# Heavy VectorE pieces placed in steps without row maxima, directions read from PSUM, values in products of 256 columns

### Which function is being tuned?

```python
h = layernorm(x)                       # pre-norm (no weights)
qkv = h @ qkv_w.T + qkv_b              # 16 query heads, 4 key/value heads of 64
scores = einsum('bqhd,bkhd->bhqk', xq * scale, repeat(xk))
x1 = x + einsum('bhqk,bkhd->bqhd', softmax(scores), repeat(xv)) @ o_w.T + o_b
# cross attention: 16 heads of 16, 64 context rows
x2 = n1 + bout + softmax(q2 @ k2.T * 0.25 + mask) @ v2 @ Wout    # n1 from layernorm(x1)
# routed part, on n2 = layernorm(x2)
cluster_idx = argmax(calibrate(n2 @ cluster_sigs.T)); tile_idx = argmax of the gates in it
comp = tanh(gelu(n2 @ cw1 + cb1) @ cw2 + cb2)
hh   = relu(einsum('ni,nig->ng', comp, w1[tile_idx]) + b1[tile_idx])
mag  = einsum('ng,ngo->no', hh, w2[tile_idx]) + b2[tile_idx]
y    = layernorm(n2 + mag * directions[tile_idx] * output_scale) * gamma + beta
# the output adds y to the residual
```

### Which lines change?

Pieces of work get a new phase, ROOM: LATE, but only in steps where the maxima's turn is ScalarE's. Statistics, the cross softmax, the picking of the first maximum and the final sum move to it; several steps are placed EARLY that were LATE, and ALONE is gone. The values' projection is made in pieces of two row tiles with all 256 columns, in place of four row tiles with 128; values get three buffers. The table lookup by one-hot product is split into the small columns and the directions; the directions are read by VectorE straight from PSUM, where ScalarE had copied them to SBUF. The cross weights lie in the place of the transposed norms, x has statistics buffers of its own, and one step more stands between `pick_one` and its transposes.

```diff
 def x_prep(plan, t):
-    yield LATE
+    yield ROOM
     plan.put("x_stats", t)
-    yield LATE
+    yield EARLY
     plan.put("x_rstd", t)
...
-def v_projection(plan, b, half, c):
-    plan.put_in_bank("v_proj", b, half, c)
-    yield LATE
-    plan.put("v_split", b, half, c)
+def v_projection(plan, b, c, pair):
+    plan.put_in_bank("v_proj", b, c, pair)
+    yield LATE
+    plan.put("v_split", b, c, pair)
...
-    yield LATE
+    yield ROOM
     plan.put("first_max", j, which)
...
         if n != count:
-            yield LATE
+            yield ROOM if n < count else LATE
...
-        yield ALONE if n >= 2 and n % 2 == 0 and n < count else EARLY
+        yield EARLY
...
     plan.put("pick_one", j)
+    yield LATE
     yield EARLY
     plan.put_in_bank("pickT", j)
     yield LATE
     plan.put("pickT_ev", j)
     yield EARLY
+    plan.put_in_bank("gathered", j)
+    yield LATE
+    plan.put("gathered_ev", j)
+    yield LATE
+    plan.put("spline", j)
+    yield LATE
+    plan.put("mag", j)
+    yield EARLY
     for pair in range(nt // 2):
-        for i in range(2 * pair, 2 * pair + 2):
-            plan.put_in_bank("gathered", j, i)
-        yield LATE
-        for i in range(2 * pair, 2 * pair + 2):
-            plan.put("gathered_ev", j, i)
-        yield EARLY if pair < nt // 2 - 1 else LATE
-    plan.put("spline", j)
-    yield LATE
-    plan.put("mag", j)
-    for pair in range(nt // 2):
+        plan.put_in_bank("directions", j, pair)
+        yield LATE if pair else ROOM
         plan.put("y", j, pair)
-        yield LATE
+        if pair < nt // 2 - 1:
+            plan.put("y_stats", j, pair)
+            yield EARLY
+    yield ROOM
+    plan.put("y_stats", j, nt // 2 - 1)
     plan.put("stats", j, 3)
-    yield LATE
+    yield EARLY
     plan.put("rstd", j, 3)
...
+        room = (step + MAX_AHEAD) % 2 == 0
+        filled = not background.go_on(0, LATE) and room and background.go_on(0, ROOM)
+        preps.go_on(0, LATE) or room and not filled and preps.go_on(0, ROOM)
...
-                for i in range(NT):
-                    done = three_products(
-                        ps[:, i * n:(i + 1) * n], lambda a, kc, i=i: buf[:, a, kc, i * P:(i + 1) * P],
-                        lambda a, kc: wv_hl[:, a, kc, half * n:(half + 1) * n])
+                for i in range(2):
+                    rows = slice((2 * pair + i) * P, (2 * pair + i + 1) * P)
+                    done = three_products(ps[:, i * n:(i + 1) * n], lambda a, kc: buf[:, a, kc, rows], lambda a, kc: wv_hl[:, a, kc, :])
...
+            def directions(j, pair):
+                pe.wait_ge(*freed("directions", j, pair))
+                for i in range(2):
+                    tile = 2 * pair + i
+                    done = tensor.matmul(bank("directions", j, pair)[:, i * D:(i + 1) * D], spaces[j].pickT[:, tile * P:(tile + 1) * P],
+                                         table[:, SMALL:SMALL + D], start=True, stop=True)
+                done.then_inc(S["directions"])
...
-                        out=space.b[:, i, :], in0=space.directions[:, i, :], scalar=space.mag[:, i:i + 1],
+                        out=space.b[:, i, :], in0=bank("directions", j, pair)[:, i % 2 * D:(i % 2 + 1) * D], scalar=space.mag[:, i:i + 1],
                         in1=space.b[:, i, :], op0=ALU.mult, op1=ALU.add).then_inc(S["y"])
```

More of the change, by code:

```diff
@@ L34 @@
 R_SOFTPLUS_0 = 1.442695041
-EARLY_R, EARLY, LATE, ALONE = "early float32r", "early", "late", "alone"
+EARLY_R, EARLY, LATE, ROOM = "early float32r", "early", "late", "late, where VectorE has room"
 COLUMNS = [("q_bias", PAIRS), ("k_bias", KV // 2), ("bq2", KC), ("bk2", KC), ("scaling", 1), ("cb1", 1)]
@@ L103 @@
     "k_proj": {"k_proj": 1}, "k_split": {"k_full": 2}, "k_high": {"k_high": 1}, "k_low": {"k_low": 1},
-    "v_proj": {"v_proj": 1}, "v_split": {"v_all": 1},
+    "v_proj": {"v_proj": 1}, "v_split": {"v_all": 2},
     "q_proj": {"q_proj": 1}, "q_split": {"q_high": 1, "q_low": 1},
@@ L125 @@
     "pickT": {"pickT": 1}, "pickT_ev": {"pickT_done": 1}, "gathered": {"gathered": 1},
-    "gathered_ev": {"small": 1, "directions": 1}, "spline": {"spline": 4}, "mag": {"mag": 4},
-    "y": {"y": 2, "bn_stats": 2}, "gamma": {"gamma": 1}, "beta": {"beta": 1}, "x3": {"x3": 1},
+    "gathered_ev": {"small": 1}, "directions": {"directions": 1}, "spline": {"spline": 4}, "mag": {"mag": 4},
+    "y": {"y": 2}, "y_stats": {"bn_stats": 2}, "gamma": {"gamma": 1}, "beta": {"beta": 1}, "x3": {"x3": 1},
 }
@@ L137 @@
     "route": ("route_done", "route_ev", 0), "compress": ("gelu", "gelu", 0), "comp": ("tanh", "tanh_a", 1),
-    "pickT": ("pickT_done", "pickT_ev", 0), "gathered": ("directions", "gathered_ev", 0),
+    "pickT": ("pickT_done", "pickT_ev", 0), "gathered": ("small", "gathered_ev", 0), "directions": ("y", "y", 0),
 }
@@ L498, in work_at_steps @@
     period = PAIRS * KT
-    for make, half, first in ((v_projection, 0, -3), (k_projection, 1, 2), (v_projection, 1, 6)):
-        for c in range(PER_BATCH):
-            at_step(first + c, "preps", make, 0, half, c)
+    for n in range(PER_BATCH * NT // 2):
+        at_step(n - 3, "preps", v_projection, 0, *divmod(n, 2))
+    for c in range(PER_BATCH):
+        at_step(2 + c, "preps", k_projection, 0, 1, c)
     at_step(KT, "background", setup)
@@ L507, in work_at_steps @@
         last = start + (PER_BATCH - 1) * period
+        for n in range(PER_BATCH * NT // 2):
+            at_step(last + 5 * KT + 2 + 2 * n, "preps", v_projection, b + 1, *divmod(n, 2))
         for half in range(2):
@@ L532, in attention @@
             lanes[lane].add(make(plan, *args), EARLY_R if make in (k_projection, v_projection) else EARLY)
-        crowded = units.go_on_all(EARLY_R)
+        units.go_on_all(EARLY_R)
         prepared = preps.go_on(0, EARLY_R)
[L536 to L539, removed]
+        units.go_on_all(EARLY)
+        if not prepared:
+            preps.go_on(0, EARLY)
+        if not prepared:
+            background.go_on(0, EARLY)
         u, kt = unit_at(-PV_BEHIND)
@@ L546, in attention @@
         units.go_on_all(LATE)
-        preps.go_on(0, LATE)
-        background.go_on(0, LATE)
+        room = (step + MAX_AHEAD) % 2 == 0
+        filled = not background.go_on(0, LATE) and room and background.go_on(0, ROOM)
+        preps.go_on(0, LATE) or room and not filled and preps.go_on(0, ROOM)
         u, kt = unit_at(0)
@@ L591, in __init__ @@
         self.d = new("buf_d", KC * cols)
-        self.weights = [new(f"weights{i}", HB * SC) for i in range(2)]
         self.row_stat = new("row_stat", 3, HB)
@@ L599, in __init__ @@
         self.small = new("small", nt, SMALL)
+        each = HB * SC
+        places = [self.c[:, :, :].rearrange("p a b -> p (a b)")[:, i * each:(i + 1) * each] for i in range(nt // 2)]
+        self.weights = places if nt == NT else [*places, new("weights", each)]
         words = nt * CL * 8
@@ L608, in __init__ @@
         self.mag = new("mag", nt)
+        norms = Statistics(nt, new)
+        self.stats, self.moments, self.rstd = norms.stats, norms.moments, norms.rstd
+class Statistics:
+    def __init__(self, nt, new):
+        self.nt = nt
         self.stats = new("stats", nt, 6)
@@ L612, in __init__ @@
         self.rstd = new("rstd", 2, nt)
-        self.directions = self.d[:, :].rearrange("p (i d) -> p i d", i=nt)
 class Waits:
@@ L704, in build @@
         k_chain = sb("k_chain", [P, 2, 2, KV // 2, SEQ], F32R)
-        v_all = sb("v_all", [P, KT, KV * HD])
+        values = [sb(f"values{i}", [P, KT, KV // 2 * HD]) for i in range(3)]
         q_high = [sb(f"q_high{i}", [P, CH], F32R) for i in range(3)]
@@ L713, in build @@
         prob_sum = [sb(f"prob_sum{i}", [P, CH]) for i in range(2)]
-        inv_sum = sb("inv_sum", [P, CH])
+        inv_sum = prob_sum[0]
         raw_out = sb("raw_out", [P, CH])
@@ L732, in build @@
         main = Workspace(NT, 0, sb)
+        of_x = Statistics(NT, lambda name, *shape: sb(f"x_{name}", [P, *shape]))
         def flat(buffer):
@@ L739, in build @@
         regions = [flat(buffer) for buffer in (
-            main.a, main.b, main.c, main.d, main.p2T, x_in, v_all, *main.weights, *probs)]
+            main.a, main.b, main.c, main.d, main.p2T, x_in, *values, *probs)]
         def carve(name, shape):
@@ L774, in k_diff, with values_of @@
             return x_words[:, (1 - c) * CH:(2 - c) * CH]
+        def values_of(b, half):
+            return values[(2 * b + half) % 3]
         def rows_and_place(head, g):
@@ L933, in k_proj, with v_proj @@
                                lambda a, kc: buf[:, a, kc, :]).then_inc(S["k_proj"])
[L935 to L938, removed]
+            def v_proj(b, c, pair):
+                t, n = b * PER_BATCH + c, KV * HD
+                buf, ps = xT[t % 3], bank("v_proj", b, c, pair)
+                pe.wait_ge(*freed("v_proj", b, c, pair))
                 pe.wait_ge(*after("xT_low", "x_split", t, KC - 1))
                 pe.wait_ge(*after("weights_low", "split_v"))
```

(74 more changed lines are left out.)

1 line of the change is left out of this document (removed).

### What does the profiler show before the change?

How to read it: one execution, slowest core, us unless ns; L and a number is a source line. 1 busy time by engine, 2 the same in 40 slices (tenths; PEclk the granted TensorE clock), 3 DMA queues, 4 the chain that set the end, 5 groups by cost and what they waited for, 6 DMA issues and landing times.

```text
span 1958.0 us, 27868 instructions
## 1 busy us (share of the span) xinstructions
PE 1796.9 (92%) x9300; PEld 877.3 (45%) x9300; DVE 1149.0 (59%) x2720; ACT 1176.6 (60%) x1641; POOL 935.3 (48%) x870
## 2 busy tenths in 40 slices
PE   4999999997999899998899989999899989999873
PEld 2644454453644445454454435445364444444341
DVE  5365546656367664745558565665646666575554
ACT  3367746664576765666556665666556666666533
POOL 2334535544545454554635454554454555455622
PEclk7799999998999999999999999999899999999985
DMA  5100000100200000010200000010020000000000
GB/s 157 44 10 3 1 12 1 27 7 1 65 12 1 1 13 11 1 34 1 65 2 12 1 1 23 1 27 7 1 55 1 2 1 23 1 1 1 22 1 11
DMA packets 96608, 32.33 MB, mean 17 GB/s; under 512 B 76304, under 2 KB 90704, under 8 KB 96464
## 3 DMA queue, kind: packets, MB, share of 16 engines
q1 hardware_dynamic: 96464, 30.56, 7.5%
HBM read 13.48 MB, written 4.19 MB: 9 GB/s over the span
## 4 chain that ended last, share of the span: by engine, by line
PE 72%; DVE 12%; ACT 7%; issue 5%; POOL 4%; DMA 0%; POOLq 0%; ACTq 0%; DVEq 0%; SPq 0%
PE attended L1004 20%; PE key_scores L984 18%; PE misc L912 7%; PE misc L1044 5%; PE max_scores L962 5%; PE misc L1068 3%; PE misc L1014 3%; DVE relu L1523 2%; ACT relu L1258 2%; ACT probs L1267 2%; PE misc L1089 2%; PE misc L1100 1%; PE misc L1059 1%; PE misc L917 1%; DVE running_sum L1543 1%
## 5 line engine op out<-in xcount | busy, mean ns | idle before, releaser
L1267 ACT ACTIVATE probs<-key_scores 128x1024 f32<-128x1024 f32 x512 | 524.7, 1025 | 503.9 <-PE key_scores L984 394.9
L1824 POOL TENSOR_TENSOR prob_sum<-prob_sum,probs 128x512 f32<-128x512 f32 x384 | 492.9, 1284 | 208.9 <-ACT probs L1267 183.1
L1004 PE MATMUL attended<-probs,v_all 128*64 128x512 f32 x2048 | 564.7, 624 | 0.1
L1523 DVE CUSTOM_DVE_ANT_0 relu<-max_scores,relu 128x512 f32<-128x512 f32 x512 | 332.7, 687 | 312.7 <-PE max_scores L962 311.1
L984 PE MATMUL key_scores<-q_high,k_chain 64*128 64x512 f32 x2048 | 463.6, 449 | 8.8 <-ACT probs L1267 7.9
L984 PEld LDWEIGHTS key_scores<-q_high,k_chain 64*128 64x128 f32 x2048 | 194.5, 186 | 456.2 <-issue 241.6
L1258 ACT ACTIVATE relu<-max_scores 128x1024 f32<-128x1024 f32 x256 | 261.6, 1022 | 47.9 <-PE max_scores L962 47.8
L1543 DVE TENSOR_TENSOR running_sum<-running_sum,probs 128x512 f32<-128x512 f32 x384 | 266.2, 693 | 14.1 <-ACT probs L1267 4.4
L962 PE MATMUL max_scores<-k_max,q_high 64*128 64x512 f32 x1024 | 216.6, 419 | 50.7 <-DVE row_max L1523 43.9
L1820 POOL TENSOR_TENSOR prob_sum<-probs 128x512 f32<-128x512 f32 x64 | 82.2, 1285 | 372.6 <-PE misc L1014 346.7
L984 PE MATMUL key_scores<-q_low,k_chain 64*128 64x512 f32 x1024 | 205.3, 397 | 0.0
(11 more groups left out here) (416 smaller groups left out, 2015.0 us busy)
## 6 DMA issues: line engine op xcount, KB each, us to landing
k_chain<-k_chain SPq DMA_DIRECT2D x32, 256.0 KB, 3.5
shift_row<-row_max SPq DMA_DIRECT2D x512, 0.5 KB, 2.0
buf_a<-in_x SPq DMA_DIRECT2D x8, 512.0 KB, 4.1
k_max<-k_max SPq DMA_DIRECT2D x16, 256.0 KB, 3.3
x_in<-in_x SPq DMA_DIRECT2D x7, 512.0 KB, 4.2
out_x<-buf_b SPq DMA_DIRECT2D x7, 512.0 KB, 3.0
heads_out<-in_qkv_wT SPq DMA_DIRECT2D x1, 1536.0 KB, 8.3
wo<-in_o_wT SPq DMA_DIRECT2D x1, 1024.0 KB, 6.4
```

The source lines that it names most:

```text
L1004: tensor.matmul(attended[head * HD:(head + 1) * HD, :], v_all[:, kt, g * HD:(g + 1) * HD], prob_slot(u, kt, head), start=kt == 0, stop=kt ...
L1267: scalar.activation(probs[(u * KT + kt) % len(probs)][:, :, :], key_scores[:, :, :], ACT.Exp).then_inc(S["exp"])
L1523: vector.tensor_tensor_reduce(out=relu[:, head, :], in0=max_scores[:, head, :], in1=relu[:, head, :], scale=1.0, scalar=-3.4e38, op0=ALU.a ...
L1824: gpsimd.tensor_tensor(prob_sum[1][:, :], prob_sum[1][:, :], probabilities, ALU.add).then_inc(S["prob_sum1"])
```

### What were the times without the change?

| | |
|---|---|
| median of 3 runs | 1959.91 us (1958.99 to 1967.99) |
| profiled execution, its own time | 1960.13 us |
| its span | 1958.0 us |
| mean granted clock of TensorE | 0.962 of full speed |
| TensorE busy | 1796.9 us, 92% of the span |
| VectorE busy | 1149.0 us, 59% |
| ScalarE busy | 1176.6 us, 60% |
| GpSimd busy | 935.3 us, 48% |
| chain that ended last, TensorE's share | 72% |
| the same, VectorE's, ScalarE's and GpSimd's | 12%, 7%, 4% |

### What was predicted before the run?

The prediction took TensorE to bound the kernel and summed 1960 - 22 (values) - 28 (waits) + 4 (split table product) + 6 (background jobs) = 1920 us, with a range of 1900 to 1943.

### Did it help?

Faster: a run takes 3.4% less time than it did.

The changed kernel took 1899.04 us, median of 4 runs (1897.83 to 1900.59), against 1959.45 us (1956.81 to 1967.99) for the kernel before: a ratio of 0.966 with a 95% interval of 0.963 to 0.970. The medians lie 60 us apart (their own ratio is 0.969). The forecast was 1920 us with a range from 1900 to 1943.

The account below looks back on a forecast made before the run.

Parts of the forecast that it names:

- That TensorE bounds the kernel, and only shorter TensorE work or less standing still moves the end: From 150 to 1790 us TensorE is busy 1571.04 of 1640 us; only shorter work or less of 69 us idle helps.
- Half of the values' matmuls go, 22 us: Values' product on TensorE: 384 instructions become 192 of 256 columns at the same 0.12 us each, about 22 us saved.
- Two thirds of 43 us of waits go, 28 us: TensorE's waits for VectorE's row maxima (30.0 us) and GpSimd's picked tiles (13.2 us) shrink by about two thirds, 28 us.
- the stage of the forecast: The stretch from 150 to 1790 us, where the change acts, with TensorE at a granted clock of 0.99.
- Splitting the table product adds 4 us: On TensorE, splitting the table product (56 records of 445 ns, 322 columns) adds 56 short ones, about 4 us.
- ScalarE's evictions of the directions go, but ScalarE doesn't bound: ScalarE's evictions of directions disappear, but ScalarE doesn't bound; no saving was counted.
- The background jobs outgrow their 64 steps, 6 us, and in the worst case much more: Each chunk's job already takes about 64 steps; new waits for suitable steps and leftovers add 6 us, at worst about 1985 us.
- leftover steps: Background work left at the end runs with little beside it; at worst some 30 steps at over 2 us each.

### Why the prediction had the direction and missed its range

The measured outcome is 60 us less: 1959.45 to 1899.04 us, where 1920 was forecast. The main cause is on TensorE, which bounds the kernel, and has three parts of like size. The values' product needs half as many starts: 21.7 us less busy time in the traces (50.7 to 29.0). TensorE stands still for 17.9 us less in attention (80.8 to 62.9), as heavy VectorE and GpSimd work no longer stands ahead of what it needs. And with fewer long waits its clock falls less often: its unchanged work in attention took 15.5 us less.

- **That TensorE bounds the kernel, and only shorter TensorE work or less standing still moves the end.** Right about the engine: it is 72% of the chain that ended last in both traces. But TensorE's work also got shorter with no instruction taken away, by the clock.
- **Half of the values' matmuls go, 22 us.** Right: 21.7 us, of which 19.9 in attention; a piece of 2.90 us became one of 1.69. With the product in 128 columns again the kernel took 1927.2 us, 28 us more. 15.3 us of that arose in the start, where TensorE stayed at the lower clock (0.50 granted) through four narrow pieces, while in the changed kernel it left it after two wide ones. The change shortened the start by 6.8 us, 5 us more than the values' product gave there; the forecast had no term for that.
- **Two thirds of 43 us of waits go, 28 us.** More of these waits went than hoped: in the stage of the forecast row maxima fell from 30.0 to 7.0 us and the picked tiles from 13.2 us to nothing, 36 us. But 23 us of new short waits came in attention, for the cross softmax's weights and for ScalarE's probabilities, so the idle time fell by only 17.9 us. This term was 10 us too large. With the heavy pieces in any step again the kernel took 1920.3 us; with one step less ahead of the picked tiles' transposes 1918.8 us.
- **The step that failed: waits were priced as their idle time alone, and the clock was put at nothing.** The waits for VectorE (4.6 us at the longest) should have been read together with the granted clock of the same stretch. In attention the unchanged TensorE work took 15.5 us less; the clock's shortfall, summed over windows of 10 us, was 25.6 us before and 6.9 us after. That the clock itself costs was shown by long stalls put into the changed kernel: seven waits of 4.6 us for VectorE took it to 1960.8 us, and 16.0 of the 58.4 us added in attention were TensorE's unchanged instructions at the lower clock. The forecast read the average of 0.99 over 1640 us and gave it no term, but 1% of 1640 us is 16 us.
- **Splitting the table product adds 4 us.** Right: 18.7 us busy became 22.1.
- **ScalarE's evictions of the directions go, but ScalarE doesn't bound.** No run speaks against it. With the directions copied by ScalarE again, in a step more, the kernel took 1907.5 us, with 3.5 us more in attention and no long stall. VectorE's sum takes 478 ns in the mean with the directions in PSUM. With them in SBUF it took 775 ns in the mean in the kernel before: 480 in the median, 1565 at the longest. Of two such pairs of sums there, the one beside a GpSimd that was busy for 4.68 of 5 us took 2.96 us, the next, beside an idle GpSimd, 0.87. The Trainium skill's "GPSIMD Engine Reference" (Specifications) says that GpSimd and VectorE share SBUF interfaces and contend when a VectorE instruction has two SBUF inputs; the trace agrees in these numbers, though no run took GpSimd away to prove it.
- **The background jobs outgrow their 64 steps, 6 us, and in the worst case much more.** Wrong, and the second term that failed. Counted in the plan, the longest of these jobs takes 62 steps before and 60 after. Nothing is left over at the end in either kernel, and the stretch after attention became 2.4 us shorter, so this term was 8 us off. The rows gave no sign of leftover steps; the count was a guess.

The sum came within 21 us partly by luck: the waits' term was 10 us too large and hid about a third of what the clock's missing term (15.5 us in attention, up to 5 in the start) and the leftover steps (8 us) left out.

The four parts put back one at a time cost 10.2 us (narrow values), 22.8 us (heavy pieces in any step), 12.3 us (one step less for the picked tiles) and 3.5 us (directions through ScalarE) in attention: 48.8 us against 50.0 gained. So close a sum is in part chance: the four don't together make the kernel before. With the heavy pieces in any step, for one, the cross softmax did not return to the steps with row maxima, where 40 of its 56 pieces stood before, while all 14 statistics of y and ten pickings stood there, seven of each before. What stays open is how much of each is clock in an average execution: the run with one step less varied by 9 us between executions along with its mean clock (0.970 to 0.976). Open too is which part of the change ended the three waits of 4.6 us: the place of the final sum's first pair, the statistics taken apart from it, or the read from PSUM. The place was not all: in the kernel before, two pairs of sums in steps with row maxima that took 0.88 us in place of 2.96 brought waits of 0.45 and 0.62 us only.

### What carries over to other kernels?

A wait of the engine that bounds is worth more than its idle time if the clock falls behind it: read the granted clock in narrow windows around each of the longest waits, and multiply what an average such as 0.99 lacks of 1 by the length of its stretch before calling it full. In kernels that interleave many jobs in fixed steps, ask for each slow engine which piece of its queue stands ahead of the result that the bounding engine needs next, and move that piece by a step. Look then for the new waits that the move brings: here 40 us of waits freed brought 23 us of others. Count the steps of a job in the plan rather than guess them.

### What did the runs show of the hardware?

- Back-to-back 128-column products (two-part float32 values, 27 matmuls in 6 us) kept TensorE's records gapless from 55 to 73 us and its granted clock at 0.50; with 256 columns at the same place the clock rose to 1.00 at about 56 us. A stretch that looks fully busy in the records can run at the lower clock; read the two together.
- In this format 24 products of 128 columns took 2.90 us and 12 of 256 columns 1.69 us at full clock. At the lower clock it was 5.38 us for the former and 2.93 us for the latter.
- After waits of 4.6 us the lower clock lasted about 7 to 10 us (475 to 482 us before; 331 to 341 us in the run with the stalls), well past the moment at which TensorE had work again. A wait of 1.5 us in the kernel after (it ended at 634 us) was also followed by a granted clock of 0.50 from 636 to 639 us, while after one of 1.7 us at 380 us it stayed at 1.00; here the wait's length alone doesn't decide it.
